# Two gathers of image windows under way at once, on a semaphore each for even and odd gathers

## The edit

Each image has two semaphores in place of one; its gathers 0 and 2 raise the even one, its gathers 1 and 3 the odd one. Gather 1 waits for no landing, gather 2 for that of gather 0, and gather 3 for that of gather 1. Gather 0 waits for VectorE as before. VectorE and the loads of the indices wait for both semaphores of an image. The order strings stay as they are.

```diff
-        s_win = [sem(f"n_window{i}") for i in range(QI)]
+        s_win = [sem(f"n_window{i // 2}_{('even', 'odd')[i % 2]}") for i in range(2 * QI)]
...
                 if q > 1:
                     sp.wait_ge(E["t"], q - 1)
-                    for a in range(QI):
-                        sp.wait_ge(s_win[a], 16 * NG * (q - 1))
+                    for a in range(2 * QI):
+                        sp.wait_ge(s_win[a], 8 * NG * (q - 1))
...
-                    dve.wait_ge(s_win[a], 16 * NG * (q + 1))
+                    dve.wait_ge(s_win[2 * a], 8 * NG * (q + 1))
+                    dve.wait_ge(s_win[2 * a + 1], 8 * NG * (q + 1))
...
                         if g_ == 0:
                             pool.wait_ge(s_idx[par], 8 * (q - par) + 16)
-                        if g_ == a * NG:
+                        k = g_ - a * NG
+                        if k == 0:
                             after(pool, E["part"], QI * (q - 1) + a + 1)
-                        else:
-                            pool.wait_ge(s_win[a], 16 * (NG * q + g_ - a * NG))
+                        elif k > 1:
+                            pool.wait_ge(s_win[2 * a + k % 2], 16 * (NG // 2 * q + k // 2))
                         gp.indirect_dma_start(
                             out=V[:, g_ * WLEN:(g_ + 1) * WLEN], out_offset=None, in_=t["windows"],
                             in_offset=bass.IndirectOffsetOnAxis(ap=idx[par][:, g_:g_ + 1], axis=0)
-                        ).then_inc(s_win[a], 16)
+                        ).then_inc(s_win[2 * a + k % 2], 16)
```

## The computation

```python
def _rigid_transform(X, dx, angle):
    xp = c * gx - s * gy + dx[:, 0, None, None]
    yp = s * gx + c * gy + dx[:, 1, None, None]
    ix = (yp / h * 2.0 + 1.0) * 0.5 * (w - 1)
    iy = (xp / w * 2.0 + 1.0) * 0.5 * (h - 1)
    ...   # ix0, iy0: floor; wx1, wy1: fractions; gather(): zero outside the image
    return (gather(iy0i, ix0i) * (wy0 * wx0) + gather(iy0i, ix1i) * (wy0 * wx1)
            + gather(iy1i, ix0i) * (wy1 * wx0) + gather(iy1i, ix1i) * (wy1 * wx1))

x = x + _L0_ffn_ref(_L0_cond_ref(x, ...), ...)   # ternary weights, two products, gelu
x = x + _L1_ffn_ref(_L1_cond_ref(x, ...), ...)   # attention pooling, then 2 of 4 experts
x = x + _L2_ffn_ref(_L2_cond_ref(x, ...), ...)   # language adapters, then a frequency filter
x = x + _L3_ffn_ref(_L3_cond_ref(x, ...), ...)   # category weights, then gated ternary product
```

## Where the time went without the edit

| what | value |
|---|---|
| time, median of 3 runs | 2584.3 us (2577.14 to 2584.51) |
| the profiled execution | 2576.5 us, span 2574.7 us |
| TensorE busy | 2089.3 us, 81% |
| VectorE busy | 1759.0 us, 68% |
| ScalarE busy | 1570.7 us, 61% |
| GpSimd busy | 1016.1 us, 39% |
| gathers of windows (L1204), 512 | 542.0 us busy, 1059 ns each |
| granted TensorE clock | 0.9 of full speed over the span |

### One profiled run, no edit

How to read it: one execution, slowest core, us unless ns; L and a number is a source line. 1 busy time by engine, 2 the same in 40 slices (tenths; PEclk the granted TensorE clock), 3 DMA queues, 4 the chain that set the end, 5 groups by cost and what they waited for, 6 DMA issues and landing times. The chain is left out here.

```text
span 2574.7 us, 46905 instructions
## 1 busy us (share of the span) xinstructions
PE 2089.3 (81%) x12000; PEld 1628.2 (63%) x12000; DVE 1759.0 (68%) x7891; ACT 1570.7 (61%) x2744; POOL 1016.1 (39%) x1092
## 2 busy tenths in 40 slices
PE   1344688788888888898898889999888998999965
PEld 1122466676766666676676767777766787777742
DVE  4777667676777777677787778787767554544343
ACT  1034446456666776676677677777666676666542
POOL 1445455545444544344455444444444212111110
PEclk8655699898999999999999899999989999999976
DMA  7354534344445555534555455555554445455431
GB/s 268 98 149 119 172 117 145 111 141 136 127 129 165 170 150 145 170 112 131 150 177 156 141 147 159 175 165 150 143 177 136 142 129 168 136 160 169 150 99 51
DMA packets 306117, 375.69 MB, mean 146 GB/s; under 512 B 127122, under 2 KB 251447, under 8 KB 292924
## 3 DMA queue, kind: packets, MB, share of 16 engines
q1 hardware_dynamic: 274848, 297.02, 38.6%
q0 software_dynamic: 28672, 68.21, 8.9%
q10 hardware_dynamic: 2332, 7.47, 0.7%
HBM read 291.23 MB, written 72.93 MB: 141 GB/s over the span
## 5 line engine op out<-in xcount | busy, mean ns | idle before, releaser
L1204 POOL DMA_INDIRECT w_win<-in_windows,w_idx x512 | 542.0, 1059 | 831.3 <-DMA w_win<-in_windows,w_idx 665.4
L1595 PE MATMUL bank<-moe_w,moe_hidden_T 128*128 x2528 | 640.3, 394 | 13.5 <-DVE moe_y L1037 11.5
L1579 PE MATMUL bank<-moe_xT,moe_w_tile 128*128 128x256 f32 (+1 forms) x3008 | 641.3, 358 | 8.4 <-ACT moe_xT L1364 8.3
L1579 PEld LDWEIGHTS bank<-moe_xT,moe_w_tile 128*128 128x128 f32 x3008 | 517.7, 197 | 85.2 <-ACT moe_xT L1364 14.5
L1595 PEld LDWEIGHTS bank<-moe_w,moe_hidden_T 128*128 128x128 f32 x2528 | 475.6, 197 | 88.8 <-issue 26.7
L818 DVE TENSOR_TENSOR w_prod<-w_win,w_hat 128x36 f32<-128x36 f32 x4096 | 494.3, 218 | 27.2 <-DMA w_win<-in_windows,w_idx 24.1
L1381 ACT ACTIVATE moe_hidden_T<-bank,moe_b 128x256 f32<-128x256 f32 (+1 forms) x752 | 288.8, 437 | 210.7 <-PE bank L1579 207.5
L1238 POOL DMA_INDIRECT moe_y_back<-moe_out_sorted,rows_back x128 | 129.4, 1011 | 275.9 <-DMA moe_y_back<-moe_out_sorted,rows_back 157.3
L1224 POOL DMA_INDIRECT moe_in_sorted<-c,rows x128 | 141.9, 1109 | 236.4 <-DMA moe_in_sorted<-c,rows 100.5
L1381 ACT ACT_TABLE_LOAD x129 | 165.5, 1283 | 72.9 <-PE bank L1579 70.6
L1123 DVE SCALAR_TENSOR_TENSOR hidden_back<-bank,back_stats,hidden_back 128x512 f32<-128x512 f32 x128 | 95.5, 746 | 115.9 <-ACT hidden_back L1421 115.5
(11 more groups left out here) (258 smaller groups left out, 3797.7 us busy)
## 6 DMA issues: line engine op xcount, KB each, us to landing
moe_w_tile<-in_moe_w SPq DMA_DIRECT2D x94, 1024.0 KB, 5.3
L_cond_W<-in_L_cond_W SPq DMA_DIRECT2D x128, 256.0 KB
adapters<-in_adapter SPq DMA_DIRECT2D x128, 192.5 KB
gamma_beta<-in_gamma_beta SPq DMA_DIRECT2D x128, 128.0 KB
moe_x<-moe_in_sorted SPq DMA_DIRECT2D x64, 256.0 KB
moe_out_sorted<-moe_y SPq DMA_DIRECT2D x64, 256.0 KB
x_front<-in_x SPq DMA_DIRECT2D x32, 256.0 KB
w_win<-in_windows,w_idx POOLq DMA_INDIRECT x512
```

What stands on the lines that cost most here:

```text
L1204: gp.indirect_dma_start(out=V[:, g_ * WLEN:(g_ + 1) * WLEN], out_offset=None, in_=t["windows"], in_offset=bass.IndirectOffsetOnAxis(ap=idx ...
L1579: last = te.matmul((H0, H1)[r % 2][:, (f % FPU) * TILE:(f % FPU) * TILE + width(n)], W1[n % 3][:, d * F + f * P:d * F + (f + 1) * P], XT[: ...
L1595: last = te.matmul(Y[:, u * D:(u + 1) * D], hT[:, (f % (2 * FPU)) * TILE + u * P:(f % (2 * FPU)) * TILE + (u + 1) * P], ap(moe2, weight + ...
```

## Expected

No single engine was taken to bound the middle of the run. A quarter to a half of 60 us off VectorE's idle time, 15 to 30 us, against some 5 us of costs: likeliest 2564 us, range 2532 to 2590 us.

## Timing with the edit

New time over old: 0.9556, so faster.

The changed kernel takes 2467.63 us (median of 5 runs, 2445.28 to 2474.58) against 2584.12 us before (5 runs): a ratio of 0.9556, with a 95% interval of 0.9522 to 0.9589. The profiled execution took 2445.28 us, the fastest of the five, so differences between the two profiles (131 us) are a little larger than those between the medians (116 us).

What follows compares the result with a forecast made beforehand.

Steps and rivals of the forecast that it cites:

- What a wait shrinks by: GpSimd's 301 waits for a gather's own landing each shrink by about 1.3 us or vanish, some 390 us of idle time.
- Window data for VectorE: VectorE's waits for gathered windows, only 24.1 us in all, so little of GpSimd's saving is on the path there.
- Lateness of the inverse roots: Of VectorE's 268 us of waits for GpSimd's inverse roots, 150 us is lateness; 40% of it, 60 us, goes.
- All else at nothing: Of the small work behind the gathers in GpSimd's order, only the inverse roots were given a gain in the sum.
- What reaches the end: Of VectorE's 60 us less idle time, a quarter to a half reaches the end, 15 to 30 us; much is slack.
- Where along the run: Most of the gain falls in the first 450 us, where GpSimd's waits for landings are 180.7 us.
- The other side: Orders suit old arrivals; doubled gathers delay expert weights and scatters' landings: about 2597 us; chance of over 0.3% slower 0.12.
- the 5 us or so: Cost of 128 more semaphore waits on VectorE and of gathers sharing DMA engines with loads, some 5 us.

## Afterwards

### Why the prediction was wrong in size, and what sets the time

The direction was forecast and the size was not: 0.8% (2564 us, at best 2532) where 4.4% was measured (2467.6 us, ratio 0.9556).

**The main cause.** GpSimd, by its busy share 39% used, was in fact one of the engines that bound the kernel. It works through one ordered queue, and waits there for landings of its own gathers: 665 us of window landings in 2575. All that stands behind such a wait is late: the inverse roots, the scatters to the experts' rows and the gathers back. In the middle of the run it was busy 228 us of 500 and waited for other engines in only 49 us; the rest went to landings and the gaps of issuing. Two gathers under way cut the window landings to 107 us, and its waits for other engines rose to 115 us of 500. The run that shows this left the overlap as the change has it and only occupied GpSimd again, with two small powers ahead of three in four window gathers: 2546.4 us, 104 us slower than the same kernel with the same tile and no powers (2442.9 us), which is three quarters of that kernel's lead of 139 us. Its gathers still overlapped: 183 of 379 had not landed when the next one of their image was issued, against 218 of 375 in the changed kernel and none before. So about three quarters of the lead go with the time for which the queue is held; no run divides the last quarter, 35 us, between the overlap itself and the place of the tile.

**Step by step.**

- *What a wait shrinks by.* The prediction took one issue, 1.3 us, off each of 301 waits, 390 us. Measured were 665.4 - 106.6 = 559 us. In the trace of the kernel before, other work of GpSimd stands between the two in 206 of the 384 pairs of neighbouring gathers of one image, so one gather more of grace often covers the whole wait: 301 waits became 70. The step was right in kind and nearly a third too small.
- *Window data for VectorE.* It was said to matter little, 24.1 us. It fell to 3.8 us, so this held.
- *Lateness of the inverse roots.* This is the step that failed in size. VectorE waited 268 us for the roots; 150 us of it were called lateness and 60 us were taken away. Measured, these waits fell by 205 us, to 64 us, over three times the term. The 150 us were too small already: the power of a root was read from one slow instance of 1.26 us, where the median is 0.57 us, so a root takes about 0.9 to 1.1 us and not 1.5, and some 190 of the 268 us are lateness. And no reason was given for the share of 40%; over three quarters of the waits went.
- *All else at nothing.* This is the step that failed in kind. Only the roots were priced, yet every item behind a wait in GpSimd's queue was late. With the roots alone moved ahead in the kernel before, and no second gather, their delays fell by 72% of what the change took off, and the kernel took 2568.0 us (ratio 0.9916 to the kernel before beside it), a fifth of the gain; VectorE's waits for roots fell by 133 us and its wait for windows rose by 46. With the roots alone held back in the changed kernel it took 2511.2 us (0.9706 against 0.9556), a third of the gain lost. The queue as a whole is the resource, and a sum over one kind of its customers misses the rest.
- *What reaches the end.* A quarter to a half of the time taken off VectorE's waits was let through, the rest being slack. The runs do not refute this for the roots: held back, they cost VectorE 81 us more of waits and the kernel some 39 us, about a half; moved ahead, they gave 133 us and some 22 us, a sixth. But even with the measured 205 us in the sum a quarter to a half is 51 to 102 us, and 116 were gained.
- *Where along the run.* Most was expected in the first 450 us. With the first six of 32 steps (to 371 us of the kernel before) serial again the kernel took 2515.7 us, so the start holds 39% of the gain and the later steps 61%. This step missed.
- *The clock.* It was no term of the sum. TensorE's mean granted clock rose from 0.900 to 0.925, as it idled 107 us less, and its busy time fell by 24 of the 131 us between the profiles. It looks like a gain that follows from the shorter waits; no run separates it.
- *The other side.* Denser gathers were feared to delay expert weights and scatters up to 2597 us. Even with no landing waited for within an image the kernel took 2468.0 us, the same as the changed one. No such harm was seen. No run measures the 5 us or so that were set against the gain for more semaphore waits on VectorE and for shared DMA engines.

**Why busy time misled.** A gather counts 1.06 us as busy in the profile, before and after, and the landing behind it counts as idle. The Trainium skill says the same in "Perfetto Trace Analysis", section "DMA Instruction — SWDGE (GPSIMD)": the profiler's end of such an instruction is the end of descriptor generation, not of the data movement. By that reading the trace agrees: 1.06 us busy, and then a mean wait of 2.2 us for the landing.

**Why two semaphores.** The Trainium skill, "DMA: Bandwidth & Descriptors", section "Why a DMA increments its semaphore by 16 and not by 1", asks for one semaphore per transfer under way, as a count shared by two can be filled by early parts of the later one. No run here shows what a shared one would do, nor what the further semaphores cost.

**What stays open.** The price of late scatters alone: holding scatters and gathers back in the changed kernel took 2629.5 us, slower than the kernel before, but held the roots behind them too. That they have a price of their own is likely, as the roots were delayed no more there than in the kernel before (575 us in sum against 593). And why a tile of two unused columns made the changed kernel 0.8% faster.

### What to carry to other kernels

Count an engine that waits in order for its own transfers as held, not idle: add its landing waits to its busy time, or simply ask how long it waits for other engines. In this kernel it was 49 us of 500 where the engine bound and a second transfer under way paid. Where it was 71 us or more, neither 107 us less of landing waits nor 384 small operations more moved the time; where the line lies between, and whether another kernel has it there, no run shows. Time to spare is no safety for work that stands straight behind a wait: the roots held back cost a third of the gain with 112 us of 500 to spare. Moving one kind of work ahead in the full queue brought 0.8%, freeing the queue 4.4%, so free the queue before the order is retuned.

### What the runs showed of the hardware that was not expected

- An unused tile of two columns (8 bytes a partition) in front of others moved the changed kernel from a ratio of 0.9556 (0.9522 to 0.9589) to 0.9477 (0.9452 to 0.9501). On the chip where it ran, it took 2442.9 us beside 2468.0 us for the kernel with no wait in an image and no tile. So a difference below 1% between kernels whose tiles lie differently can come from that alone, and wants such a control. The cause is open.
- 384 powers of 128 x 1 values on GpSimd (588 ns each in the median) cost nothing measurable (2437.0 us against 2442.9 without them), and 768 (578 ns each) cost 104 us. What a microsecond of this engine is worth changed within that dose.
